# A three-stage block pipeline on ScalarE, VectorE and TensorE: the logarithm issued one block further ahead, other buffer counts, and the row work ("lift") with the transpose folded into a matrix

## The edit

It does five things. ScalarE takes the logarithm of block n+2, not n+1, ahead of the exponentials. The weight buffers go from four to five and the adjacency buffers from eight to seven, which now go round through the rows and through the second stage. The loops over rows on ScalarE and VectorE are written out. In the lift the product with the second weight is taken straight from the row's sum, by a matrix that has the centring multiplied in once at the start, together with the centring product; so the transposes of the normalised row, the copy of them out of PSUM and the wait for both are gone, and the norms are scaled by the layernorm's factor afterwards; the pieces of the lift move to earlier blocks (it ends at slot 24 of 32, not 31). The planning function gets one lift cost of 2.0 us at block 0 in place of 0.9, 0.5 and 0.9 at blocks 0, 5 and 6; it now plans 116 jobs in the first stage and leaves 140, of which 86 are split and 54 not.

```diff
-NA = 8
-NX = 4
+NA = 7
+NX = 5
...
-    lift = {0: 0.9, 5: 0.5, 6: 0.9}
+    lift = {0: 2.0}
 
     def in_time(start, b):
 
         for k in range(b, b + 4):
             ready = k * place
-            if k % NB == 6:
-                start = max(start, ready + 0.7) + lift[6]
-                if start > ready + place + MX_SLACK:
-                    return False
-            start = max(start, ready) + product + (lift[k % NB] if k % NB in (0, 5) else 0.0)
+            start = max(start, ready) + product + lift.get(k % NB, 0.0)
             if start > ready + W_SLACK:
                 return False
         return True
...
             def load(i, b):
 
-                k = b % NA
+                k = (i * NB + b) % NA
                 sp.dma_start(pair[k][:, :, :], adj[i, b]).then_inc(adj_loaded[k], 16)
 
...
 
-            def logs(i, b):
-
-                k = b % NA
-                act.wait_ge(adj_loaded[k], (i * (NB // NA) + (b // NA + 1)) * 16)
-                if not (isinstance(i, int) and i * NB + b < NX):
-                    act.wait_ge(l0_done, i * NB + (b - NX + 1))
-                nc.scalar.activation(wt[b % NX][:, :, :], pair[k][:, :, :], ACT.Ln,
+            def logs(n):
+
+                act.wait_ge(adj_loaded[n % NA], (n // NA + 1) * 16)
+                if n >= NX:
+                    act.wait_ge(l0_done, n - NX + 1)
+                nc.scalar.activation(wt[n % NX][:, :, :], pair[n % NA][:, :, :], ACT.Ln,
                                      bias=TINY_R).then_inc(ln_ready, 1)
 
-            def inverses(i, b):
-
-                act.wait_ge(ln_ready, i * NB + (b + 1))
-                nc.scalar.activation(wt[b % NX][:, :, :], wt[b % NX][:, :, :], ACT.Exp,
+            def inverses(n):
+
+                act.wait_ge(ln_ready, n + 1)
+                nc.scalar.activation(wt[n % NX][:, :, :], wt[n % NX][:, :, :], ACT.Exp,
                                      scale=-2.0).then_inc(inv_ready, 1)
 
-            def exps(i, b):
-
-                act.wait_ge(z_ready, i * NB + (b + 1))
-                nc.scalar.activation(wt[b % NX][:, :, :], wt[b % NX][:, :, :], ACT.Exp,
+            def exps(n):
+
+                act.wait_ge(z_ready, n + 1)
...
-            def step(i, first=False, last=False):
-                for b in range(NB):
-                    more = not (last and b + 1 >= NB)
-                    if more:
-                        logs(i, b + 1)
-                    if not first:
-                        lift(i - 1, b)
-                    if more:
-                        inverses(i, b + 1)
-                    exps(i, b)
-
-            logs(0, 0)
-            inverses(0, 0)
-            step(0, first=True)
-            with act.Fori(1, NB - 1) as i:
-                step(i)
-            step(NB - 1, last=True)
+            logs(0)
+            logs(1)
+            inverses(0)
+            for n in range(NB * NB):
+                i, b = divmod(n, NB)
+                if n + 2 < NB * NB:
+                    logs(n + 2)
+                if i > 0:
+                    lift(i - 1, b)
+                if n + 1 < NB * NB:
+                    inverses(n + 1)
+                exps(n)
 
             def split_tan(b):
                 act.wait_ge(tan_ready, b + 1)
@@ -488,10 +476,10 @@
             def split(m, u):
...
+                dve.wait_ge(fold_done, 1)
+                v.tensor_copy(w1c_sb[:, :], mx_ps[:, 1, 0:P + 1]).then_inc(fold_ready, 1)
...
                 if k == 5:
                     after_mark()
-                    mark(v.tensor_tensor(sq[:, :, :], row[:, :, :], row[:, :, :], ALU.mult))
+                    link(v.tensor_tensor(sq[:, :, :], row[:, :, :], row[:, :, :], ALU.mult))
+                    v.tensor_reduce(q(4), sq[:, :, :], AX, ALU.add).then_inc(var_ready, 1)
                 if k == 6:
-                    after_mark()
-                    v.tensor_reduce(q(0), sq[:, :, :], AX, ALU.add).then_inc(var_ready, 1)
+                    v.tensor_copy(s[:, 17, :].rearrange("p (k t) -> p k t", k=2), mx_out[:, :, :, P])
+                    mark(v.tensor_copy(mx[:, :, :].rearrange("p (k t) f -> p k t f", k=2), mx_out[:, :, :, 0:P]))
+                if k == 7:
+                    after_mark()
+                    mark(v.tensor_tensor(sq[:, :, :], mx[:, :, :], mx[:, :, :], ALU.mult))
+                if k == 8:
+                    after_mark()
+                    mark(v.tensor_reduce(q(5), sq[:, :, :], AX, ALU.add))
                 if k == 8:
                     dve.wait_ge(rstd_ready, i + 1)
-                    v.tensor_scalar(q(30), q(0), 1.0 / P, LN_EPS, ALU.mult, ALU.add)
+                    v.tensor_scalar(q(30), q(4), 1.0 / P, LN_EPS, ALU.mult, ALU.add)
 
                     mark(v.scalar_tensor_tensor(q(31), q(2), -0.5, q(2), ALU.mult, ALU.mult))
                 if k == 9:
@@ -654,38 +651,24 @@
                     mark(v.scalar_tensor_tensor(q(3), q(30), 1.5, q(2), ALU.add, ALU.mult))
                 if k == 10:
                     after_mark()
+                    link(v.tensor_tensor(q(31), q(3), q(3), ALU.mult))
+                    both = q(31).to_broadcast([P, 2, T])
+                    link(v.tensor_tensor(q(14, 2), q(4, 2), both, ALU.mult))
+                    v.tensor_scalar(q(14, 2), q(14, 2), MIN_NORM2, None, ALU.max).then_inc(norms_ready, 1)
+                if k == 11:
                     v.tensor_tensor(row[:, :, :], row[:, :, :], wide(3), ALU.mult).then_inc(x1_ready, 1)
-                    mark(v.tensor_tensor(q(30), q(0), q(3), ALU.mult))
-                if k == 11:
-                    after_mark()
-                    link(v.tensor_tensor(q(31), q(30), q(3), ALU.mult))
-                    v.tensor_scalar(q(4), q(31), MIN_NORM2, None, ALU.max)
-                if k == 13:
-                    dve.wait_ge(x1_turned, i + 1)
-                    v.tensor_copy(x1_t[:, :, :], turned[:, :, :]).then_inc(x1t_ready, 1)
-                if k == 15:
-                    dve.wait_ge(mx_done, i + 1)
-                    v.tensor_copy(s[:, 17, :].rearrange("p (k t) -> p k t", k=2), mx_out[:, :, :, P])
-                    mark(v.tensor_copy(mx[:, :, :].rearrange("p (k t) f -> p k t f", k=2), mx_out[:, :, :, 0:P]))
-                if k == 16:
-                    after_mark()
-                    mark(v.tensor_tensor(sq[:, :, :], mx[:, :, :], mx[:, :, :], ALU.mult))
-                if k == 17:
-                    after_mark()
-                    mark(v.tensor_reduce(q(31), sq[:, :, :], AX, ALU.add))
-                if k == 18:
-                    after_mark()
-                    v.tensor_scalar(q(5), q(31), MIN_NORM2, None, ALU.max).then_inc(norms_ready, 1)
-                if k == 20:
+                if k == 12:
                     dve.wait_ge(roots_ready, i + 1)
                     v.tensor_scalar(q(10), q(8), ART_MAX, None, ALU.min)
                     v.tensor_tensor(q(11), q(7), q(6), ALU.subtract).then_inc(clip_ready, 1)
-                if k == 22:
+                    mark(v.tensor_tensor(q(9), q(9), q(3), ALU.mult))
+                if k == 14:
 
                     dve.wait_ge(art_ready, i + 1)
+                    after_mark()
                     link(v.tensor_tensor(q(15), q(12), q(13), ALU.subtract))
                     v.tensor_tensor(q(15), q(15), q(14), ALU.mult).then_inc(arg_ready, 1)
...
-            def lift(i, b):
-
-                if b == 0:
-
-                    pe.wait_ge(o_ready, i + 1)
-                    for t in range(T):
-                        last = mm(turned[:, t, :], o_t[:, t, :], center_sb[:, :], start=True, stop=True)
-                    last.then_inc(o_turned, 1)
-                if b == 5:
-
-                    pe.wait_ge(x1_ready, i + 1)
-                    for t in range(T):
-                        last = nc.tensor.transpose(turned[:, t, :], row[:, t, :], eye_sb[:, :])
-                    last.then_inc(x1_turned, 1)
-                if b == 6:
-                    pe.wait_ge(x1t_ready, i + 1)
-                    for t in range(T):
-                        last = mm(mx_out[:, t // 2, t % 2, :], x1_t[:, t, :], w1c_sb[:, :], start=True, stop=True)
-                    last.then_inc(mx_done, 1)
+            def lift(i):
+
+                pe.wait_ge(o_ready, i + 1)
+                for t in range(T):
+                    mm(turned[:, t, :], o_t[:, t, :], center_sb[:, :], start=True, stop=True)
+                for t in range(T):
+                    last = mm(mx_out[:, t // 2, t % 2, :], o_t[:, t, :], w1c_sb[:, :], start=True, stop=True)
+                last.then_inc(o_turned, 1)
 
             def own_layer1(i, b, odd):
 
...
+            mm(mx_ps[:, 1, 0:P + 1], center_sb[:, :], w1c_sb[:, :], start=True, stop=True).then_inc(fold_done, 1)
+            pe.wait_ge(fold_ready, 1)
```

More of the change, by code:

```diff
@@ L23 @@
 TINY_R = 1e-18
-PLACE, MX_SLACK, W_SLACK = 5.68, 0.0, 7.0
+PLACE, W_SLACK = 5.68, 7.0
 EXTRA_ROW = {4: NB - 1, 5: NB - 2, 6: NB - 1}
@@ L94, in late_row @@
     return [b for q, b in LATE if q == r]
-NL = 7
+NL = NA
```

(132 more changed lines are left out.)

## The computation

```python
# x: (8192, 128) f32, adj: (8192, 8192) f32, mostly zeros, values up to 2.05
def layer0(z, dist, W, B):
    sens = exp(-(1.0 / dist - 1.0) ** 2 / 0.5)
    return where(dist < 1.0, sens, 0.0) @ (z @ W + B)

def layer1(x, adj, weight, bias):       # on the Poincare ball
    h = proj(mobius_matvec(weight, x))  # needs |x|, x @ weight.T and its norm
    h = proj(mobius_add(h, proj(expmap0(bias))))
    s = adj @ logmap0(h)
    return proj(expmap0(relu(logmap0(proj(expmap0(s))))))

x = layernorm(x + layer0(x, adj, W0, B0))
y = layernorm(x + layer1(x, adj, W1, b1))
```

## Where the time went without the edit

| what | value |
|---|---|
| time, median of 3 executions | 1951.8 us (1949.45 to 1952.87) |
| profiled execution: span | 1950.2 us |
| TensorE busy | 1810.7 us (93%) |
| ScalarE busy | 1670.0 us (86%) |
| VectorE busy | 1692.3 us (87%) |
| last block of ScalarE in the first stage ends | 1467.4 us |
| last product of the first stage (L899) ends | 1481.5 us |
| adjacency load of 1 MB, issue to landing, by the page | 5.6 us |
| the same for a block of `other` | 6.9 us |

### Profiler output for the unedited kernel

One profiled execution on the slowest core, in us unless ns is written; L12 is line 12 of the kernel. 1 busy time (PEld: TensorE's weight loads), 2 busy tenths in 40 slices (PEclk: granted clock), 3 DMA queues, 4 the chain that ended last, 5 costly groups with the idle time before them and its releaser, 6 DMA issues.

```text
span 1950.2 us, 15165 instructions
## 1 busy us (share of the span) xinstructions
PE 1810.7 (93%) x4959; PEld 903.7 (46%) x4959; DVE 1692.3 (87%) x1903; ACT 1670.0 (86%) x1379; POOL 76.5 (4%) x126
## 2 busy tenths in 40 slices
PE   6877779798999898999999999999999999999995
PEld 3423324343444343444444444444444566666663
DVE  6998999999998999998989998999994687877787
ACT  8999999999999999999999999999992465555554
POOL 0000000000000000000000000000000000000001
PEclk9999989899999999999999999999999999999997
DMA  8555556676767666666666575666757999999993
GB/s 348 194 181 192 195 208 234 222 272 238 295 252 270 218 261 237 232 255 256 243 236 251 209 260 205 240 248 222 260 220 260 332 365 365 359 384 371 372 347 115
DMA packets 76063, 508.32 MB, mean 261 GB/s; under 512 B 9312, under 2 KB 10208, under 8 KB 18016
## 3 DMA queue, kind: packets, MB, share of 16 engines
q1 hardware_dynamic: 66240, 475.49, 65.4%
q0 software_dynamic: 9760, 31.99, 4.7%
HBM read 491.45 MB, written 15.99 MB: 260 GB/s over the span
## 4 chain that ended last, share of the span: by engine, by line
PE 43%; ACT 31%; DVE 13%; issue 12%; DMA 0%; SPq 0%; ACTq 0%; DVEq 0%; POOL 0%
PE acc L899 16%; ACT wt L418 10%; ACT wt L430 10%; ACT wt L424 8%; PE acc L993 7%; PE acc L928 7%; PE acc L940 3%; DVE wt L610 3%; PE acc L983 3%; DVE pair_lo L791 3%; PE acc L985 3%; PE acc L984 3%; DVE wt L604 2%; ACT pair_hi L494 1%; DMA pair<-in_adj 0%
## 5 line engine op out<-in xcount | busy, mean ns | idle before, releaser
L899 PE MATMUL acc<-wt,msg 128*128 128x512 f32 x2048 | 943.9, 609 | 97.3 <-DVE wt L610 97.3
L604 DVE SCALAR_TENSOR_TENSOR wt<-pair,wt 128x2048 f32<-128x2048 f32 x256 | 586.1, 2289 | 106.3 <-ACT wt L424 103.8
L899 PEld LDWEIGHTS acc<-wt,msg 128*128 128x128 f32 x2048 | 390.8, 195 | 602.4 <-issue 478.9
L610 DVE SCALAR_TENSOR_TENSOR wt<-pair,wt 128x2048 f32<-128x2048 f32 x256 | 584.7, 2284 | 0.0
L418 ACT ACTIVATE wt<-pair 128x2048 f32<-128x2048 f32 x256 | 485.3, 1896 | 9.3 <-PE acc L899 8.2
L424 ACT ACTIVATE wt<-wt 128x2048 f32<-128x2048 f32 x256 | 488.2, 1907 | 5.3
L430 ACT ACTIVATE wt<-wt 128x2048 f32<-128x2048 f32 x256 | 485.0, 1895 | 0.0
L791 DVE TENSOR_TENSOR pair_lo<-pair,pair_hi 128x1024 fp32r<-128x1024 f32 x174 | 210.1, 1219 | 76.7 <-ACT pair_hi L494 75.5
L928 PE MATMUL acc<-pair,tan 128*128 128x512 f32 x504 | 226.6, 592 | 0.0
L993 PE MATMUL acc<-pair,tan 128*128 128x512 f32 x440 | 196.2, 592 | 0.0
L494 ACT ACTIVATE pair_hi<-pair 128x1024 fp32r<-128x1024 f32 x174 | 174.8, 1048 | 16.3 <-PE acc L985 13.7
(11 more groups left out here) (156 smaller groups left out, 740.0 us busy)
## 6 DMA issues: line engine op xcount, KB each, us to landing
pair<-in_adj SPq DMA_DIRECT2D x398, 1024.0 KB, 5.6
other<-in_adj SPq DMA_DIRECT2D x51, 1024.0 KB, 6.9
early_sums<-part POOLq DMA_DIRECT2D x29, 256.0 KB, 5.5
part<-early_sums POOLq DMA_DIRECT2D x29, 256.0 KB, 6.7
x_in<-in_x_cols POOLq DMA_DIRECT2D x16, 256.0 KB, 5.8
tan<-in_x_cols SPq DMA_DIRECT2D x4, 1024.0 KB, 13.4
x_rows<-row POOLq DMA_DIRECT2D x16, 256.0 KB, 3.3
x_in<-x_rows POOLq DMA_DIRECT2D x16, 256.0 KB, 6.3
```

The source lines that it names most:

```text
L604: v.scalar_tensor_tensor(buf, pair[b % NA][:, :, :], 0.5, buf, ALU.subtract, ALU.mult).then_inc(z_ready, 1)
L610: v.scalar_tensor_tensor(buf, pair[b % NA][:, :, :], 1.0, buf, ALU.is_lt, ALU.mult).then_inc(w_ready, 1)
L899: last = mm(acc0[odd][:, :], msg[:, b, t, :], wt[b % NX][:, t, :], start=(b == 0 and t == 0), stop=(b == NB - 1 and t == T - 1))
```

## Measured

Change in run time: -0.79%.

The changed kernel takes 1936.91 us (median of 4 executions, 1936.76 to 1937.51) against 1952.34 us before (4 executions, 1949.45 to 1954.26): ratio 0.9921, 95% interval 0.9907 to 0.9935.

A forecast was written before the change was run, and what follows sets the result against it. ScalarE was taken to bound the first stage up to about row 9, TensorE from row 10 on and through the second stage. Sum: -16 - 3 + 1 + 4 = -14 us, so 1938 us, range 1920 to 1954 us.

The forecast's parts named there:

- What bounds the kernel: ScalarE up to about row 9, TensorE from row 10 on: First stage: ScalarE busy 88 to 90 of 91 us per row, then TensorE without idle time, through the second stage too.
- 16 us from ScalarE's order over rows 0 to 9: Logarithm one block further ahead: 1.2 us a row, with short waits some 1.6 us, so 16 us off over rows 0 to 9.
- 3 us from four transposes less per row on TensorE: TensorE loses transposes of 0.44 us per row; in the seven lifts from row 9 on, 3 us off.
- VectorE's lift pressed into fewer blocks is a loss, part of 4 us: VectorE, busy 83 of 91 us, has its lift in fewer blocks; with late adjacency data, 4 us off the gain.
- Late adjacency data, the other part of the 4 us: Adjacency loads have about two blocks less lead before their logarithm; with VectorE's denser lift, 4 us off the gain.
- Two jobs moved to the first stage: +1 us: Two jobs move from second stage to first at about the same TensorE cost; +1 us for the split one.
- the strongest rival: Seventh buffer freed too late among second-layer jobs, ScalarE stops at many blocks: about 1977 us; slower had 0.10.

## Afterwards

### Why the prediction was right in its time and wrong in its reasons

**The main cause.** The new lift gave the 15.4 us, and most of them because the lift of a row now ends at VectorE's slot 24 and no longer at slot 31, on the edge to the next row. With the folded lift alone, put on the kernel before with its order, buffers, plan and loops, the time was 1938.1 us, 15.4 us below the 1953.5 us beside it. With the same folded lift but its later pieces in the old slots it was 1956.7 us, and nothing of the gain was left. At the old edge VectorE does three wide operations of 0.7 us, in some rows a fourth, ahead of the new row's first masks. In row 7 its first mask ended 6.6 us after the row's start (the start of ScalarE's second exponential of block 0), and 4.6 us after it with the fold in its own slots. TensorE's first product of row 7 came after 3.23 us of idle time and took 5.19 us, where it takes 3.70 us with the fold in its own slots. TensorE then has the row's centring product and two jobs of the second layer to do and frees the weight buffers late. ScalarE, which has no time to spare in rows 3 to 9, stood idle for 2.6 us in each of rows 6 and 7, 2.2 us of them waiting for a weight buffer; 0.43 us is left with the fold. Rows 3 to 9 became 9 us shorter with the fold (637.8 to 628.8 us); 6.4 us of these were waits for weight buffers, 1.5 us waits for the row's variance. Rows 10 to 14, where TensorE is the bound and saves its four transposes, became 3.8 us shorter, and did so in the old slots too.

**Step by step.**

- *What bounds the kernel: ScalarE up to about row 9, TensorE from row 10 on.* This held in the main. With the fold alone rows 3 to 9 went to 89.8 us each, 89.4 us of them ScalarE's own work, and rows 10 to 14 to 89.9 to 91.1 us, with 0 to 1.3 us of idle time on TensorE. But before the change rows 6 to 8 took 91.9 to 92.2 us for 89.6 us of ScalarE's work: the engine that bounds these rows was itself held up by TensorE. The sum counted only short waits there, with the 0.4 us a row for the lift and the buffers.
- *16 us from ScalarE's order over rows 0 to 9.* This step failed. The sum took 1.6 us a row: 1.2 us from the 0.12 us between a logarithm and its own exponential, and 0.4 us for short waits. The first part was well sized, with 1.17 us measured in rows 1 to 3; the second did not show there. And only seven of ten rows had a saving: putting the order back on the kernel after cost 1.8 us, 1938.7 us against 1936.9. Row 0 starts 3.1 us later with two logarithms ahead, because the second adjacency load is not there; rows 4 to 6 lose 3.1 us to late loads; and TensorE is the bound later. The Trainium skill ("ScalarE: Activation LUTs", section "What ACT_TABLE_LOAD costs") says that back-to-back activations overlap by about 93 ns. The trace agrees: operations of 1.89 us start 1.80 us apart, and in this kernel the overlap is lost where the second waits for the first (1.93 us from start to start).
- *3 us from four transposes less per row on TensorE.* The right mechanism, somewhat too small: 0.44 us a row forecast, 0.75 us a row measured in rows 10 to 14 (458.1 to 454.3 us with the fold alone). Row 12 became 0.46 us shorter, which is the transposes; the four others became 0.81 to 0.83 us shorter, and in them ScalarE had waited 1.4 to 1.6 us for the row's variance before and waits 1.1 us for the norms with the fold. This part stays when the later pieces are put back at the row's edge (453.9 us).
- *VectorE's lift pressed into fewer blocks is a loss, part of 4 us.* This step had the wrong sign. A small loss is there: with the fold alone ScalarE waits 1.1 us for the norms in four of the rows 10 to 14. But the gain at the edge is far larger. The step looked at VectorE's sum, 83 of 91 us, and took a denser lift for a risk. VectorE's idle time is spread over the row in small pieces, and the denser lift fitted in; what matters is what stands behind a piece. At the edge it stands in front of three things at once: the new row's first masks, the sum of the finished row for the next lift, and, through the masks, the products that free the buffers.
- *Late adjacency data, the other part of the 4 us.* Too small: 13.4 us of waits from 30 to 1440 us and 3.1 us at the start. They cost less than they add up to, as 5.5 us of the waits lie in rows 10 and 11, where TensorE is the bound; the start and rows 4 to 6 lost 6.2 us together.
- *Two jobs moved to the first stage: +1 us.* The second stage did fall by 6.1 us. With the old plan on the new kernel the time was 1934.6 us, so the new plan cost 2.3 us by the medians where +1 us was forecast, at the edge of what the intervals tell apart.

So the sum of -14 us came out near -15.4 us by luck: a gain counted some nine times too high (the order, 16 us for 1.8) stood in the place of one that was missed (the edge). What the strongest rival said, that the seventh buffer is freed too late and ScalarE stops, is real: with the old lift in the new kernel ScalarE waits 17.2 us for loads and 22.1 us for TensorE, and the kernel takes 1966.9 us. With the new lift the same waits are 13.4 and 4.9 us.

**What stays open.** Going back to the late slots moves nine pieces on VectorE and five on ScalarE, not only the three wide operations at the edge; that those three carry the loss is read from the trace, and was not tried alone. The old lift in earlier slots was not run, so what the slots are worth without the fold is not known. Nor was it divided how much of ScalarE's waits comes from the late mask and how much from TensorE's slower product behind it (5.19 for 3.70 us). Why the old lift with the new order, buffers and plan is 13.6 us slower than before was not divided further.

### What to carry to other kernels

When work of a finished row is spread over the slots of the next, look at its last piece first: place it so that it is done before the edge, where the next row's first masks, the finished row's sum and the extra jobs all queue behind it. A slack on average (83 of 91 us) says nothing on the edge; put the timelines of two engines there side by side. And a change of many parts is to be divided before it is explained: here one part, the new lift, gave all the gain, the loops written out gave nothing, and all the other parts without the new lift cost 13.6 us. Running one block further ahead uses up lead of the loads, and here a buffer was taken from the loads as well: rows 1 to 3 gained 1.2 us each, and rows 4 to 6 lost as much to late loads. Whether eight adjacency buffers would have kept the gain was not tried.

### What the runs showed of the hardware

The granted clock of TensorE reacts to the row's edge. Windows of 10 us from 650 us on, three before the change and then one with the fold alone (us, then busy time of TensorE, its weight loads, VectorE, ScalarE and GpSimd, granted clock, DMA share, GB/s):

```profile
650.00:660.00 10.00, 5.99 (x11) 2.61 (x12) 9.97 (x9) 9.97 (x6) 0.00 (x0) 0.87 0.55 204
660.00:670.00 10.00, 10.00 (x29) 4.84 (x28) 10.00 (x9) 9.57 (x6) 1.61 (x3) 0.96 0.56 183
670.00:680.00 10.00, 10.00 (x25) 4.42 (x24) 9.33 (x9) 8.15 (x7) 0.00 (x0) 1.00 0.67 246
```

```profile
650.00:660.00 10.00, 8.15 (x32) 4.44 (x31) 9.56 (x8) 9.94 (x6) 1.07 (x2) 1.00 0.53 187
```

Before, TensorE idles for 2.24 and 3.23 us ahead of two products, the mean granted clock is 0.87 over the first window, that is 2.4 GHz with a part at 1.2 GHz, and the eight passes take 5.19 us instead of 3.70. Then TensorE is busy without a break, and the clock is back at 1.00 from 670 us on. With the fold it idles for 1.84 us twice and the clock stays at 1.00. By whole rows, the mean granted clock is 0.98 in each of rows 6 to 9 before and 1.00 with the fold alone. The Trainium skill ("TensorE: Matmul & The Clock Gate", part 1) puts it that "the default state is throttled, and activity releases the throttle"; the trace agrees, with 0.87 behind the idle time and 1.00 after the busy stretch. A late start so costs twice in this row: 3.23 us of waiting and then 1.5 us of slower passes (5.19 - 3.70).
